# Norms and MLP of a Swin-like stack in 32x32 TensorE tiles, with centring in the weights and half 0's MLP begun inside the last units

### Which function is being tuned?

```python
def block(x, shift, mask, ...):                  # x: (B, 1024, 32)
    h = layernorm(x, n1g, n1b)                   # (x - mu) * rsqrt(var + eps) * g + b
    xw = windows(roll(h, -shift))                # 8x8 windows of 64 tokens
    q, k, v = split_heads(xw @ qw + qb)          # 8 heads of 4
    o = softmax(q * SCALE @ k.T + bias + mask) @ v
    x = x + roll(unwindow(o @ pw + pb), shift)
    h2 = layernorm(x, n2g, n2b)
    return x + gelu(h2 @ f1w + f1b) @ f2w + f2b  # 32 -> 64 -> 32

t = layernorm(x, pe_g, pe_b)
for i, shift in enumerate((0, 4)):
    t = block(t, shift, mask if shift else None, ...)
# then a non-local layer on each image, t: (32, 1024)
f = softmax(t.T @ t)
out = Wz @ (f @ (Wg @ t + bg)) + bz + t
```

### What was edited?

Norms: centring runs in 32x32 tiles and is used for the squares alone. The variances come out already broadcast to all 32 channels of an image, so the four broadcasting products and the kept copy of the centred values are gone; Ln and Exp work on 128x512 instead of 128x128. Norms 1 to 4 multiply the uncentred tokens by the factor; the weights behind them are multiplied by the centring matrix once. The MLP uses 32x32 tiles. Half 0's second norm moves into the last unit but one of a block, its expansion into the last; the GELU stands ahead of the last unit's inverted sums. The prologue goes half by half; the first block's bias rows are copied by DMA instead of ScalarE, and GpSimd makes the second block's masked biases and weights in units 0 to 4 of block 0. Most `keep_clock` calls are gone.

```diff
...
+        centres = ps[:, 4:8, 0:P]
+        spreads = ps[:, 4:8, P:2 * P]
+
+        def quarter(n, h, j):
+
+            return (h * HALF + j * P + (SHIFT * SIDE if n == 4 else 0)) % TOK
 
         def centred(pe, n, h, src):
 
-            for first, count, to in token_half(n, h):
-                mm = nc.tensor.matmul(pcen(n, h)[:, to:to + count], centre, src[:, first:first + count], start=True, stop=True)
+            for j in range(QUAD):
+                at = quarter(n, h, j)
+                for i in range(QUAD):
+                    r = slice(C * i, C * i + C)
+                    mm = nc.tensor.matmul(centres[C * j:C * j + C, i], centre[r, r], src[r, at:at + P], start=True, stop=True)
             mm.then_inc(s_cen[h], 1)
...
+            for i in range(QUAD):
+                for j in range(QUAD):
+                    r = slice(C * j, C * j + C)
+                    mm = nc.tensor.matmul(spreads[C * i:C * i + C, j], share[r], sq[r, h, i * P:(i + 1) * P],
+                                          start=True, stop=True)
             mm.then_inc(s_var[h], 1)
...
+        def aligned(h):
+
+            return ps[:, 2 + h, :]
+
+        def centred_aligned(pe, h):
+
+            nc.tensor.matmul(aligned(h), centre, half_cols(xa, h), start=True, stop=True).then_inc(s_al[h], 1)
...
-            nc.vector.tensor_tensor(half_cols(dst, h), half_cols(dst, h), pbc(n, h), ALU.mult).then_inc(s_norm[h], 1)
+            nc.scalar.activation(lnv[:, h].rearrange("p (j t) -> p j t", j=QUAD), spreads, ACT.Ln,
+                                 bias=const("eps")).then_inc(s_ln[h], 1)
+            act.wait_ge(s_ln[h], n + 1)
+            after(act, s_norm[h], n)
+            nc.scalar.activation(rs[:, h], lnv[:, h], ACT.Exp, scale=-0.5).then_inc(s_rstd[h], 1)
+
+        def normalised(dve, n, h, src, dst):
+            dve.wait_ge(s_rstd[h], n + 1)
+            at = quarter(n, h, 0)
+            count = min(HALF, TOK - at)
+            for first, to, size in ((at, 0, count), (0, count, HALF - count)):
+                if size:
+                    o = slice(h * HALF + to, h * HALF + to + size)
+                    op = nc.vector.tensor_tensor(dst[:, o], src[:, first:first + size], rs[:, h, to:to + size], ALU.mult)
+            op.then_inc(s_norm[h], 1)
...
+            nc.vector.scalar_tensor_tensor(half_cols(xa, h), aligned(h), v("pe_g"), rs[:, h], ALU.mult, ALU.mult)\
+                .then_inc(s_norm[h], 1)
...
 
-            return ps[:, 2 + f if h else 3 - f, :]
+            return ps[:, (2, 4)[h] + f, :]
+
+        def folded(h):
+
+            return ps[:, (2, 6)[h]:(4, 8)[h], 0:HALF // 2]
...
+            for i in range(QUAD):
+                for f in range(2):
+                    r, o = slice(C * i, C * i + C), C * ((i + f) % QUAD)
+                    at = 3 * C + C * f
+                    mm = nc.tensor.matmul(hidden(h, f)[o:o + C], level[r, blk, at:at + C], half_cols(hn, h)[r],
+                                          start=True, stop=True)
+            mm.then_inc(s_f1[h], 1)
...
+            for first in range(2):
+                for i in range(QUAD):
+                    for part in range(2):
+                        f = (first + part) % 2
+                        g = C * ((i + f) % QUAD)
+                        mm = nc.tensor.matmul(folded(h)[C * i:C * i + C, part], v(f"r2{blk}")[g:g + C, C * f:C * f + C],
+                                              ge[g:g + C, h, f, part * (HALF // 2):(part + 1) * (HALF // 2)],
+                                              start=(first == 0), stop=(first == 1))
+                if first == 0:
+                    mm.then_inc(s_half[h], 1)
+                    pe.wait_ge(s_half[h], blk + 1)
             mm.then_inc(s_f2[h], 1)
...
+            for part in range(2):
+                o = slice(h * HALF + part * (HALF // 2), h * HALF + (part + 1) * (HALF // 2))
+                bank, from_rows, to_rows = [t.rearrange("p (y x) -> p y x", x=SIDE) for t in (folded(h)[:, part], xa[:, o], xb[:, o])]
+                for x0, x1, tx in ((SHIFT, SIDE, 0), (0, SHIFT, SIDE - SHIFT)):
+                    op = nc.vector.scalar_tensor_tensor(to_rows[:, :, tx:tx + x1 - x0], bank[:, :, x0:x1], v("f2b0"),
+                                                        from_rows[:, :, x0:x1], ALU.add, ALU.add)
             op.then_inc(s_mres[h], 1)
...
-        EXP_BANKS = (1, 4, 5, 7)
+        EXP_BANKS = (4, 5, 6, 7)
...
             for u in range(u0, end):
                 b = u % 2
                 if u == end - 1:
-
-                    pe.wait_ge(a_red, 4 * end)
-                    pe.wait_ge(a_res, u0 + n // 2)
-                    centred(pe, mlp, 0, src)
+                    pe.wait_ge(s_ln[0], mlp + 1)
                 exp_scores(u, b)
-                if u == u0:
-                    ahead(4)
                 if u + 1 < end:
                     max_scores(u + 1, 1 - b, 0)
                     max_scores(u + 1, 1 - b, 1)
                 else:
-                    pe.wait_ge(s_kept[0], mlp + 1)
-                    variances(pe, mlp, 0)
+                    pe.wait_ge(a_red, 4 * end)
+                    expand(pe, blk, 0)
                 if u + 2 < end:
                     queries_keys(u + 2, b)
                 if u + 1 < end:
...
+                if u == end - 2:
+                    pe.wait_ge(a_exp, 4 * u + 4)
+                    pe.wait_ge(a_res, u0 + n // 2)
+                    centred(pe, mlp, 0, src)
                 sums(u, b)
+                if u == end - 2:
+                    variances(pe, mlp, 0)
                 if u - 2 >= u0:
                     project(u - 2, b, min(u + 2, end))
 
             denominators(end - 1, 1)
-            factors(pe, mlp, 0)
-            expand(pe, blk, 0)
-            pe.wait_ge(a_res, end - 2)
             project(end - 2, 0, end)
-            keep_clock(5, 5)
             contract(pe, blk, 0)
-            keep_clock(5, 6)
+            if blk == 0:
+                pe.wait_ge(s_mres[0], 1)
+                centred(pe, 3, 0, xb)
+                variances(pe, 3, 0)
             project(end - 1, 1, end)
...
-                if u == end - 1:
+                if u == end - 2:
+                    squares(act, mlp, 0)
+                sums_copy(u, b)
+                if u == end - 2:
                     deviations(act, mlp, 0)
-                sums_copy(u, b)
-            invert_sums(end - 1, 1)
             table(GELU)
             for f in range(2):
                 gelu(act, blk, 0, f)
             table(EXP_AND_LN)
+            invert_sums(end - 1, 1)
...
             for u in range(u0, end):
                 b = u % 2
+                if u == end - 1:
+                    normalised(dve, mlp, 0, tokens, hn)
...
+        def gains(pool, blk):
+
+            g = gained[:, blk]
+            nc.gpsimd.tensor_scalar(g[:, 0:C], v(f"rq{blk}")[:, 0:C], v(f"n1g{blk}"), SCALE, ALU.mult, ALU.mult)
+            nc.gpsimd.tensor_scalar(g[:, C:3 * C], v(f"rq{blk}")[:, C:3 * C], v(f"n1g{blk}"), 0.0, ALU.mult, ALU.add)
+            nc.gpsimd.tensor_scalar(g[:, 3 * C:], v(f"r1{blk}"), v(f"n2g{blk}"), 0.0, ALU.mult, ALU.add).then_inc(s_gain, 1)
+
+        def plevel(blk):
+            return ps[:, 1, 256 * blk:256 * blk + 3 * C + HID]
+
+        def level_tensor(pe):
+
+            pe.wait_ge(s_gain, 2)
+            for blk in range(2):
+                mm = nc.tensor.matmul(plevel(blk), centre, gained[:, blk], start=True, stop=True)
+            mm.then_inc(s_lvl, 1)
...
         def attention_zeros(pool):
 
@@ -956,12 +961,17 @@
         def bias_by_query(act):
 
             act.wait_ge(s_bq0, 32)
+            nc.scalar.activation(byr[:], byq[:, 0], ACT.Copy).then_inc(s_byr, 1)
+
+        def bias_rows_plain(sp):
+
+            sp.wait_ge(s_byr, 1)
             for a in range(2):
                 other = slice(64 - 64 * a, 128 - 64 * a)
-                op = nc.scalar.activation(
-                    kbx[other].rearrange("p b (w a) h m -> p (b w) a (h m)", a=2)[:, :, a],
-                    byq[other, 0].unsqueeze(1).broadcast_to([64, 4, NH * WTOK]), ACT.Copy)
-            op.then_inc(s_bk0, 1)
+                for b in range(2):
+                    to = kbx[other].rearrange("p b (w a) h m -> p b a w (h m)", a=2)[:, b, a]
...
+                if u == 0:
+                    pool.wait_ge(s_bm, 32)
+
+                pool.wait_ge(a_kb, 2 * min(u + 3, UNITS0))
+                if u < 4:
+                    bias_masked(u).then_inc(p_mask, 1)
+                    pool.wait_ge(p_mask, u + 1)
+                if u == 4:
+                    weights_pool(pool, 1)
+                    pool.wait_ge(s_wset, 2)
...
-            keep_clock(5, 4)
-            for h in range(HALVES):
-                pe.wait_ge(s_x[h], 16)
-                centred(pe, 0, h, xa)
-            for h in range(HALVES):
-                variances(pe, 0, h)
-            keep_clock(5, 3)
-            for h in range(HALVES):
-                factors(pe, 0, h)
```

(192 more changed lines are left out.)

118 lines of the change are left out of this document (27 added, 91 removed).

### What did one profiled run look like?

The page is one execution under the profiler, slowest core; times in us unless marked ns, Lnnn a source line. Parts: engine busy times, 40 slices in busy tenths (PEclk is TensorE's granted clock), DMA queues, the critical chain, the costliest instruction groups (busy, mean ns, idle before and its releaser), DMA issues.

```text
span 279.8 us, 7179 instructions; the slowest of 8 cores (276.3 to 279.8 us)
## 1 busy us (share of the span) xinstructions
PE 243.8 (87%) x2782; PEld 159.4 (57%) x2782; DVE 176.4 (63%) x291; ACT 177.4 (63%) x429; POOL 119.0 (43%) x148
## 2 busy tenths in 40 slices
PE   1894999999989899776999999879799999999981
PEld 1463756666655658344666676556557555656430
DVE  2075959999992214727897987512369978888222
ACT  1496347878876737724787777474451677778780
POOL 3182948988884303505797979210000001111111
PEclk9999589999999999959999999999999999999997
DMA  6800000000006000000000330000215630100100
GB/s 177 257 6 0 2 1 4 1 2 2 2 4 152 2 2 0 0 0 2 1 2 2 80 77 4 2 2 0 56 27 116 158 79 7 23 18 21 22 11 19
DMA packets 6897, 9.43 MB, mean 34 GB/s; under 512 B 1840, under 2 KB 3920, under 8 KB 6864
## 3 DMA queue, kind: packets, MB, share of 16 engines
q1 hardware_dynamic: 6416, 8.20, 12.0%
q10 hardware_dynamic: 448, 0.79, 1.2%
HBM read 3.06 MB, written 0.52 MB: 13 GB/s over the span
## 4 chain that ended last, share of the span: by engine, by line
PE 43%; DVE 6%; issue 5%; ACT 2%; POOL 0%; DVEq 0%; POOLq 0%
PE ps L1029 12%; PE ps L1086 6%; PE ps L535 3%; PE ps L517 2%; PE ps L512 2%; PE ps L359 2%; PE ps L502 2%; PE ps L523 2%; DVE mneg L734 2%; PE ps L519 2%; PE ps L397 1%; PE ps L541 1%; PE ps L1100 1%; PE ps L408 1%; PE ps L1069 1%
## 5 line engine op out<-in xcount | busy, mean ns | idle before, releaser
L817 POOL TENSOR_TENSOR kbx<-k,cst 64x1024 fp32r<-64x1024 f32 x30 | 63.8, 2127 | 24.3 <-PE ps L502 12.3
L734 DVE TENSOR_REDUCE mneg<-ps 128x8 f32<-128x512 f32 x64 | 42.6, 688 | 13.6 <-PE ps L502 12.7
L646 ACT ACTIVATE ex<-ps 128x512 f32<-128x512 f32 x64 | 35.0, 602 | 23.0 <-PE ps L523 21.5
L1138 DVE TENSOR_REDUCE m<-ps 128x1 f32<-128x512 f32 x64 | 39.9, 676 | 10.0 <-PE ps L1029 9.9
L1029 PE MATMUL ps<-rop,lop 127*128 127x512 f32 (+1 forms) x128 | 41.5, 437 | 2.0 <-ACT ex L1213 0.9
L718 DVE TENSOR_TENSOR qx<-q,cst 128x1024 f32<-128x1024 f32 x16 | 38.6, 2413 | 0.0
L1213 ACT ACTIVATE ex<-ps 128x512 f32<-128x512 f32 x64 | 34.7, 604 | 5.6 <-PE ps L1029 5.5
L1227 POOL TENSOR_TENSOR tmp<-nd,rcp 128x128 f32<-128x128 f32 x7 | 3.2, 459 | 79.7 <-DVE rcp L1154 79.7
L359 PE MATMUL ps<-cst 128*128 128x128 f32 x168 | 26.5, 300 | 6.1 <-DMA cst<-shape_constants 6.1
L502 PE MATMUL ps<-kbx,qm 128*128 128x512 f32 x64 | 26.6, 460 | 4.1 <-DVE mneg L734 4.0
L1029 PEld LDWEIGHTS ps<-rop,lop 127*128 127x128 f32 (+1 forms) x128 | 22.0, 189 | 14.0 <-DVE m L1138 4.6
(11 more groups left out here) (123 smaller groups left out, 382.7 us busy)
## 6 DMA issues: line engine op xcount, KB each, us to landing
kbx<-bmq SPq DMA_DIRECT2D x4, 256.0 KB, 4.5
kbx<-bmq SPq DMA_DIRECT2D x8, 128.0 KB, 2.8
lop<-hi SPq DMA_DIRECT2D x6, 128.0 KB, 2.3
rop<-hi SPq DMA_DIRECT2D x6, 128.0 KB, 2.4
cst<-shape_constants SPq DMA_DIRECT2D x1, 752.0 KB, 11.0
xa<-x_dram ACTq DMA_DIRECT2D x2, 256.0 KB, 7.3
byk<-biases_dram SPq DMA_DIRECT2D x4, 128.0 KB, 9.9
xq<-xb SPq DMA_DIRECT2D x32, 16.0 KB, 1.8
```

Source lines behind the costliest of these rows:

```text
L646: nc.scalar.activation(ex[:, b, i, :], ps[:, EXP_BANKS[i], :], ACT.Exp).then_inc(a_exp, 1)
L734: nc.vector.tensor_reduce(mneg[:, b, NH * t:NH * t + NH], ps[:, 2 + at % 2, :].rearrange("p (h m) -> p h m", h=NH), AX_X, ALU.max, negate= ...
L817: nc.gpsimd.tensor_tensor(pairs(kbx, b, a)[r], k32[r, b].unsqueeze(2).broadcast_to([64, 2, NH, WTOK]), head8[r].unsqueeze(1).unsqueeze(3). ...
L1138: nc.vector.tensor_reduce(m16[:, i % 2, nb, half:half + 1], ps[:, m % 3, :], AX_X, ALU.max).then_inc(n_red, 1)
```

### How long did it take before?

| | |
|---|---|
| time, median of 3 | 281.09 us (280.43 to 282.21) |
| the profiled execution | 281.62 us, span of its traced core 279.8 us |
| busy | TensorE 87%, ScalarE 63%, VectorE 63%, GpSimd 43% |
| chain that ended last | TensorE 43%, VectorE 6%, issue 5%, ScalarE 2% of the span |

### What happened to the run time?

New time over old: 0.9888, so faster.

The changed kernel takes 278.2 us (277.96 to 278.55) against 281.4 us of the kernel before beside it: a ratio of 0.9888 (0.9853 to 0.9924), 3.2 us less. It is faster by about 1%, and the 270 us forecast is missed, as is the range of 264 to 278, by a little. The traced core's span is 276.6 us, against 279.8 us.

A forecast was written before the change was run, and what follows sets the result against it. Bound where the change acts: a serial chain through four engines. 281 less 15 us of gains plus 3 us of costs gives about 269, stated as 270 us, range 264 to 278; faster by over 1%: 0.85.

The forecast's parts named there:

- the forecast's own terms: Whole kernel: 15 us together from block 1's staging, its first scores, the end of block 1 and the prologue; 3 us of costs.
- The chain is serial, and the change shortens it: After both blocks: a serial chain through four engines; staging about 6 us earlier, first scores another 2, block 1's end 4.5.
- Another such stretch would cost about 1.5 us: Fillers go; the clock was 0.59 in the first units, and another such low stretch would cost about 1.5 us.
- The clock term: TensorE's clock with fillers gone: a cost of about 1.5 us for another low stretch.
- The contraction: In the chain: 1.88 us, becomes tiles of 32 rows that can run side by side, should take about half.
- Fillers go: Spare products are removed, so TensorE's clock may have another low stretch, costing about 1.5 us.
- The forecast's own case for the other side: Clock low after both blocks, GpSimd delays block 0's units: all gain eaten, 284 us; slower by over 1%: 0.08.
- GpSimd would show 1.5 of its 6 us: Block 0: GpSimd gets four bias copies and the second block's weights, some 6 us, of which perhaps 1.5 us shows.
- The prologue by halves, 2.5 us: Prologue, before block 0's units: it gives about 2.5 us of the 15 us gain.
- unit 7 would wait for the norm of half 0: End of block 0: exps and norms share banks, so unit 7 waits for unit 6's Ln; no time given.

### Why was the prediction wrong?

The forecast was 270 us; the change gave 278.2 us, 3.2 us less than before where 11 were expected. The main cause is TensorE's clock: in the passages between the stages the new 32x32 products, in waits that the old fillers (spare products) no longer fill, leave it at its lower level for much of the time. With broad 128x128 spare products put into those waits and nothing else changed, the kernel took 272.6 us, 5.6 us less. The forecast had 1.5 us for it, so the clock is 4.1 of the 8.2 us that were missing. GpSimd's new work in block 0 cost 2.8 us where 1.5 were forecast: moved back, it left 275.4 us. The remaining 3 us or so are gains that came smaller than forecast.

With both costs undone the kernel took 270.3 us. That this is the forecast's number is partly luck: without the two costs the forecast's own terms give 266 us (281 less 15). The prologue gave nothing of its 2.5 us and the passages 10.4 of 12.5 us, while the first unit of block 1 gave 3.8 us that no term held (10.53 us before, 6.71 in that run).

- **The chain is serial, and the change shortens it: right.** From the last unit of block 0 to the staged window it forecast 6 us, from there to the first scores 2 us, and 4.5 us after block 1. The traces show 4.4 us, a loss of 1.05 us, and 2.05 us. With the clock kept up by broad fillers they show 5.1, 1.0 and 4.4 us. So these terms came to 10.5 of 12.5 us at a clock that the change did not keep.

- **"Another such stretch would cost about 1.5 us": the step that failed.** The clock term was mis-sized, 1.5 us forecast and 5.6 us measured. It was priced as one more low stretch. The clock was 0.69 on average from the last sums of block 0 for 29 us, up to unit 8, and 0.76 in the 28 us after block 1. With the clock at 1.00 the passage after block 0 is 2.8 us shorter, the first unit of block 1 1.3 us and the passage after block 1 2.4 us. Products on the serial chain took longer: centring 0.74 us against 0.51, the first scores 2.02 against 1.12. The contraction was to take half of 1.88 us; it took 1.45 us even at the full clock, in two halves of which the second waits for the first, and 1.76 us as it was.

- **"Fillers go": named, but only half of the cause.** The forecast's own case for the other side, the clock low after both blocks and GpSimd slowing every unit, is what came; it was to cost the whole gain, and cost most of it. But taking 44 fillers out of the two passages of the kernel before left the time as it was (280.85 us, ratio 0.9992): its 128-row products held the clock at 1.00 from the last sums of block 0 up to the staged window, with TensorE busy 10.43 of 13.83 us, and 1.9 us were gained there where fillers had stood in the way; most of it was lost again later, above all after block 1, at a clock of 0.89 instead of 1.00. And 62 fillers in the waits of the changed kernel, as 32x32 products, left it at 277.3 us: TensorE was busy 7.06 of the 8 us after block 0's last sums, and the clock fell to 0.50 and stayed at 0.50 to 0.54 for 11 us in which its records leave no gap. Broad ones, busy 7.58 of 7.98 us in the same place, kept it at 1.00. Thin products and missing broad ones act together; neither missing fillers nor idle waits alone explain it. Which property of a broad product holds the clock was not tried. The Trainium skill ("TensorE: Matmul & The Clock Gate", Part 1) has the clock at half rate after idleness and at full rate after sustained activity; the two levels agree with the 0.50 and 1.00 seen here, but a rule that counts busy time alone does not agree with the run of thin fillers.

- **GpSimd would show 1.5 of its 6 us: nearly right, in size and in reason.** The units of block 0 grew by 1.94 us, and by nothing once the work was moved back (41.75 us against 41.70 before). In the units with the new copies GpSimd was full: busy 21.44 of 22.82 us. What the forecast did not say is where this comes out. VectorE's spread of the maxima, on which the scores wait, now started inside GpSimd's key spreads and took 1353 ns instead of 693, and the length of the units followed it. The Trainium skill ("SBUF — State Buffer", Who interferes with whom) says that a VectorE instruction with two SBUF inputs contends with a GpSimd instruction that reads SBUF, and that the one that starts first holds the other up. The trace agrees: started 0.6 us into a 2.1 us key spread, the maxima's spread took 1.85 us.

- **The prologue by halves, 2.5 us: wrong.** The first window was staged 2.0 us earlier (20.58 against 22.59 us), but unit 0's exponentials came 1.2 us later on the traced cores, 0.7 by the medians of all eight. TensorE's first query product stood at 25.50 us against 25.56 before, behind the folded biases that VectorE finished at 25.40 and that it waits for; the second came 1.8 us later, since ScalarE's value copies now stand behind its query copies; and the clock was 0.51 from 18 us on, where it had been 1.00 up to 25 us. Taking out the six fillers in front of the first maxima brought the first exponentials 1.3 us forward by the medians of the cores and the time nowhere (278.3 us), since unit 0 to unit 7 then took 1.6 us more, for a reason that stays open. Why the clock is low already from 18 us was not tried.

- **One term had no price, one no mention.** The forecast said that unit 7 would wait for the norm of half 0, which shares its banks, and put no time to it: 0.79 us more. Block 1's units gained 1.81 us that no term held: the first one gained 2.47 (8.06 us to the next against 10.53), where the end of half 1's norm used to stand, and the later ones lost 0.66.

### What carries over to other kernels?

When a change replaces broad matrix products by small tiles on a serial chain, price the chain at both levels of TensorE's clock, and look at the granted clock of each stretch, not at its mean; here the same kernel lost 5.6 us to it and got them back with broad spare products in its waits. Spare products are part of the design of the products around them: taken away from broad ones they changed nothing in sum here, put beside thin ones they were worth 2%. Count an engine's free time unit by unit before giving it more work: most of GpSimd's idle time was a single wait elsewhere, and what did not fit came out as waits of VectorE.

### What did the runs show of the hardware that was not expected?

TensorE's clock fell while the engine was busy: with 32x32 products in the waits after block 0 it was busy 7.06 of 8.00 us when the granted clock went from 1.00 to 0.50, and it stayed at 0.50 to 0.54 on average for the next 10.8 us although the records, about two thirds of them 32x32 products, leave no gap there; with as many 128x128 products of as many columns in the same waits it stayed at 1.00. In the kernel before without its fillers, of 128-row products, it stayed at 1.00 with TensorE busy 10.43 of 13.83 us. And a VectorE operation of 0.69 us took 1.85 us when it started inside a key spread of GpSimd.
